# Weighing attention windows in pairs, with four buffers of turned weights and the row maximum in PSUM

## The edit

Windows are weighed two at a time, at every second step, into the two halves of bank 4, and one copy takes both out; the ninth window goes alone. The turned weights have four buffers in place of two. For windows 3 to 8 the negated row maximum is first written to PSUM bank 6 and is multiplied from there into SBUF.

```diff
+PT_BUFS = 4
...
+def weighed_at(g):
+
+    w = g - 3
+    return [w - 1, w] if w > 0 and w % 2 else [w] if w == NWIN - 1 else []
...
-        ex, pT, pr = (carve3(2, BANK) for _ in range(3))
+        ex, pr = (carve3(2, BANK) for _ in range(2))
+        pT = carve3(PT_BUFS, BANK)
...
-                pe.wait_ge(s["o_ok"], n + 1)
+                if w % 2 == 0:
+                    pe.wait_ge(s["o_ok"], n + 1)
                 for hp in range(PAIRS):
                     for h in range(2):
                         head = slice(hp * P + h * DH, hp * P + (h + 1) * DH)
-                        mm = pe.matmul(ps[h * DH:(h + 1) * DH, 4, hp * WIN:(hp + 1) * WIN], vtok[:, w, head],
-                                       pT[:, n % 2, head], start=True, stop=True, skip_group_check=True)
+                        out0 = (w % 2 * PAIRS + hp) * WIN
+                        mm = pe.matmul(ps[h * DH:(h + 1) * DH, 4, out0:out0 + WIN], vtok[:, w, head],
+                                       pT[:, n % PT_BUFS, head], start=True, stop=True, skip_group_check=True)
...
-                    if g >= 3:
-                        weigh(l, g - 3)
+                    for w in weighed_at(g):
+                        weigh(l, w)
...
-                act.wait_ge(s["o_ps"], n + 1)
-                act.copy(pT[:, n % 2, :], ps[:, 2 + n % 2, :]).then_inc(s["pt_ok"], 1)
+                if n >= PT_BUFS:
+                    act.wait_ge(s["o_ps"], n - PT_BUFS + 3)
+                act.copy(pT[:, n % PT_BUFS, :], ps[:, 2 + n % 2, :]).then_inc(s["pt_ok"], 1)
...
-                own.done(dve.tensor_reduce(m, ps[:, n % 2, :].rearrange("p (a j) -> p a j", j=P), AX, ALU.max,
+                raw_max = ps[:, 6, n % 2 * PAIRS:(n % 2 + 1) * PAIRS] if w > min(LATE_INV_AT) + 1 else m
+                own.done(dve.tensor_reduce(raw_max, ps[:, n % 2, :].rearrange("p (a j) -> p a j", j=P), AX, ALU.max,
                                            negate=True))
                 own.wait()
-                dve.tensor_tensor(m, m, qinv[:, w + 1, :], ALU.mult).then_inc(s["max_ok"], 1)
+                dve.tensor_tensor(m, raw_max, qinv[:, w + 1, :], ALU.mult).then_inc(s["max_ok"], 1)
...
-            def head_out(l, w):
-
-                dve.wait_ge(s["o_ps"], NWIN * l + w + 3)
-                dve.tensor_copy(oT[:, :, w * WIN:(w + 1) * WIN],
-                                ps[:, 4, 0:PAIRS * WIN].rearrange("p (a i) -> p a i", i=WIN)).then_inc(s["o_ok"], 1)
+            def head_out(l, windows):
+
+                w, k = windows[0], len(windows)
+                dve.wait_ge(s["o_ps"], NWIN * l + w + k + 2)
+                dve.tensor_copy(oT[:, :, w * WIN:(w + k) * WIN].rearrange("p a (s i) -> p a s i", i=WIN),
+                                ps[:, 4, 0:k * PAIRS * WIN].rearrange("p (s a i) -> p a s i", s=k, i=WIN))\
+                    .then_inc(s["o_ok"], k)
...
-                    if g >= 3:
-                        head_out(l, g - 3)
+                    if weighed_at(g):
+                        head_out(l, weighed_at(g))
```

## The computation

```python
def local_attention(q, k, v):                 # 8 heads of 64, windows of 64 queries
    bq = q.reshape(b, h, w, WINDOW, d) * QK_SCALE
    bk, bv = (look_around(bk), look_around(bv))   # the window before and the own one: 128 keys
    sim = jnp.einsum('bhwid,bhwjd->bhwij', bq, bk)
    sim = jnp.where(mask, -jnp.finfo(sim.dtype).max, sim)
    attn = jax.nn.softmax(sim, axis=-1)
    out = jnp.einsum('bhwij,bhwjd->bhwid', attn, bv)
...
for l in range(DEPTH):                        # DEPTH = 2
    x = x + o @ wo
    ...
    h = a * gelu(g)
    x = x + h @ w2 + b2
```

## The kernel as it stood

| what | value |
|---|---|
| time, median of 3 | 512.11 us (510.92 to 513.02) |
| the profiled execution's own time | 510.51 us |
| its span on the slowest core | 507.2 us |
| PE / DVE / ACT / POOL busy over the span | 79% / 84% / 68% / 68% |
| window 395 to 403 us (8 us): PE / DVE / ACT / POOL busy | 7.68 / 7.76 / 7.11 / 3.15 us |
| window 403 to 414 us (11 us): PE / DVE / ACT / POOL busy | 9.38 / 6.91 / 5.92 / 3.77 us |

### Its profile

How to read it: one execution, slowest core, us unless ns; L and a number is a source line. 1 busy time by engine, 2 the same in 40 slices (tenths; PEclk the granted TensorE clock), 3 DMA queues, 4 the chain that set the end, 5 groups by cost and what they waited for, 6 DMA issues and landing times.

```text
span 507.2 us, 7159 instructions; the slowest of 8 cores (504.3 to 507.2 us)
## 1 busy us (share of the span) xinstructions
PE 403.1 (79%) x2116; PEld 249.2 (49%) x2124; DVE 424.6 (84%) x766; ACT 346.6 (68%) x596; POOL 346.1 (68%) x269
## 2 busy tenths in 40 slices
PE   7899357777777777777777777788997988997986
PEld 4745334444444444444444444446555866556863
DVE  2747999999999999999999999966678957578853
ACT  2139668888888888888888888861456833535831
POOL 1260199999999999999999999971643423442320
PEclk9799659999999999999999999998899999998999
DMA  7801543343433433533334333100630000030000
GB/s 161 249 1 22 188 146 125 120 146 124 146 123 119 140 124 115 146 125 145 122 125 146 127 124 125 43 0 2 227 83 2 1 1 1 1 85 0 1 1 23
DMA packets 17032, 46.96 MB, mean 93 GB/s; under 512 B 2402, under 2 KB 5140, under 8 KB 16740
## 3 DMA queue, kind: packets, MB, share of 16 engines
q1 hardware_dynamic: 16532, 46.11, 28.2%
q0 software_dynamic: 176, 0.33, 0.4%
q10 hardware_dynamic: 288, 0.08, 0.1%
HBM read 44.11 MB, written 0.57 MB: 88 GB/s over the span
## 4 chain that ended last, share of the span: by engine, by line
DVE 35%; PE 26%; issue 21%; POOL 11%; DMA 3%; ACT 1%; DVEq 1%; SPq 0%; POOLq 0%; ACTq 0%
DVE arena L1179 13%; DVE arena L1188 11%; POOL arena L1491 9%; DVE arena L1171 4%; PE ps L629 3%; PE ps L688 3%; PE ps L630 2%; PE ps L637 2%; PE ps L426 2%; DMA ident<-in_k_ident 2%; PE ps L724 2%; PE ps L502 1%; PE ps L494 1%; DMA arena<-b_rows 1%; PE ps L698 1%
## 5 line engine op out<-in xcount | busy, mean ns | idle before, releaser
L1491 POOL TENSOR_TENSOR arena<-arena 128x836 f32<-128x836 f32 x128 | 248.6, 1966 | 26.7 <-DVE arena L1144 26.7
L1188 DVE TENSOR_TENSOR_SCAN arena<-ps,arena 128x580 f32<-128x580 f32 x128 | 181.9, 1421 | 2.4
L874 ACT ACTIVATE ps<-arena 128x1024 f32<-128x1024 f32 x128 | 143.2, 1119 | 40.7 <-DVE arena L1188 31.7
L568 PE MATMUL ps<-ident,arena 128*128 128x128 f32 x512 | 82.3, 284 | 71.2 <-DVE arena L1188 55.4
L575 PE MATMUL ps<-arena,ident 128*128 128x512 f32 x256 | 132.4, 599 | 0.1
L568 PEld LDWEIGHTS ps<-ident,arena 128*128 128x128 f32 x512 | 54.9, 143 | 133.6 <-DVE arena L1188 107.1
L884 ACT ACTIVATE arena<-ps,arena 128x256 f32<-128x256 f32 x256 | 105.1, 460 | 3.1 <-PE ps L568 3.1
L1179 DVE SCALAR_TENSOR_TENSOR arena<-ps,arena 128x444 f32<-128x444 f32 x128 | 76.1, 595 | 0.5 <-DVE arena L1171 0.5
L1543 POOL TENSOR_TENSOR arena<-arena 128x512 f32<-128x512 f32 x18 | 18.8, 1042 | 37.0 <-DVE arena L1336 37.0
L575 PEld LDWEIGHTS ps<-arena,ident 128*128 128x128 f32 x256 | 39.1, 193 | 0.9 <-ACT arena L884 0.9
L582 PEld LDWEIGHTS ps<-arena,ident 128*128 128x128 f32 x128 | 24.1, 188 | 31.1 <-issue 12.6
(11 more groups left out here) (198 smaller groups left out, 563.0 us busy)
## 6 DMA issues: line engine op xcount, KB each, us to landing
arena<-b_rows SPq DMA_DIRECT2D x64, 512.0 KB, 3.6
arena<-c_rows SPq DMA_DIRECT2D x8, 272.0 KB, 4.5
arena<-arena SPq DMA_DIRECT2D x4, 512.0 KB, 5.5
first_weights<-in_k_tables SPq DMA_DIRECT2D x1, 1280.0 KB
arena<-in_k_tables SPq DMA_DIRECT2D x1, 1280.0 KB
first_weights<-in_ffn_wqkv SPq DMA_DIRECT2D x1, 768.0 KB
arena<-in_ffn_wqkv SPq DMA_DIRECT2D x1, 768.0 KB
xT<-in_x SPq DMA_DIRECT2D x2, 256.0 KB, 4.8
```

What stands on the lines that cost most here:

```text
L568: mm = pe.transpose(bank[:, b * DI + m * P:b * DI + (m + 1) * P], hst[G % STATES][:, m, tokens], ident[:])
L874: act.activation(decay(m), steps[:, m, :], ACT.Exp, scale=A[:, m, G:G + 1]).then_inc(s["da_ok"], 1)
L1188: dve.tensor_tensor_scan(hst[G % STATES][:, m, :], decay(m)[:, WARM:], dBu[G % 3][:, m, WARM:], start[:, G % 2, m:m + 1], ALU.mult, ALU.ad ...
L1491: pool.tensor_tensor(dBu[G % 3][:, m, EARLY:], du[:, m, EARLY:], B_row[G % ROWS_B][:, EARLY:], ALU.mult)\
```

## Timing with the edit

Slower: a run takes 0.82% more time than it did.

The changed kernel takes 515.9 us (median of 4, 515.63 to 517.45) against 512.03 us of the kernel before (median of 4). The ratio is 1.0082, with a 95% interval of 1.0054 to 1.0111: slower by 0.8%. The profiled execution took 515.63 us, with a span of 513.5 us on core 1, the slowest.

What follows compares the result with a forecast made beforehand. TensorE and VectorE were both taken as full in the steady loop, with the tail's chain setting the end. 2 x 1.3 + 0.4 - 2 x 0.15 = +2.7 us gave 514.8 us, between 511.3 and 517.3 us.

Steps and rivals of the forecast that it cites:

- The tail's term: Tail of both attention loops: later last row sum and two windows weighed ahead of the norm's broadcast, +1.3 us each layer.
- the later row sum: Loop tail: copy out and last row sum start later by a 0.6 us group and the longer copy, together about +0.7 us.
- a second window weighed ahead of the broadcast: Loop tail, after the last turn: two windows instead of one weighed ahead of the norm's broadcast, +0.6 us more.
- The early pairs: First layer's loop: window 0's weighing moves from beside a 0.43 us TensorE idle into the full stretch, about +0.4 us once.
- The relief of VectorE: Six windows a layer: small multiply shortened, about 0.35 us less VectorE work each, at most 0.3 us per layer on the path.
- the strongest way to the other side: Loop from window 3: freed VectorE and fewer TensorE switches save 4.2 us against 2.7 more, giving 510.6 us; no separate chance.
- The 0.15 us a layer that was subtracted: Both loops: likely half of the at most 0.3 us path gain per layer from VectorE's relief, taken off the sum.

## Looking back

### Why the prediction was right, and short in its sum

**The outcome and its main cause.** Slower was forecast, 514.8 us within 511.3 to 517.3 us; measured were 515.9 us against 512.03 us. The main cause is the tail of each attention loop: with windows 4 and 5 weighed together, VectorE's copy out of the pair starts later and takes longer than the single copy did, the last row sum stands behind it, and all that follows waits for that sum; then two windows in place of one are weighed ahead of the broadcast of the norm. TensorE's longer wait for the sum also brings its clock down. From the matmul that makes the deviations for the norm to that broadcast the kernel before took 5.06 us on every core, the changed one 6.21 us at best and 6.50 and 6.69 us in the mean of the two layers. With the pairs kept and only the last row sum put ahead of that copy, the stretch took 5.20 us and the kernel 512.91 us; with windows 4 to 8 weighed singly it took 5.06 us, and the kernel 512.7 us. The cause that was forecast, the tail, is the one that the runs show; that the 2.7 us forecast came so near to the terms without the clock is in part luck, as the sum at the end shows.

**The tail's term, 1.3 us a layer.** It was put together from 0.7 us for the later row sum and 0.6 us for a second window weighed ahead of the broadcast. The trace has 0.69 us and 0.47 us, 1.16 us a layer: the mechanism held, the second part was a little too large. The 0.7 us were given as a group of 0.6 us weighed ahead of the copy and a longer copy. The copy starts 0.41 us later and holds the sum up 0.28 us longer: before, it had stood behind other work of VectorE, so that part of the second window's weighing was hidden.

**The early pairs, +0.4 us once.** It was forecast that window 0, weighed next to an idle place of TensorE before, would fall in the full stretch, the middle of the loop, where TensorE has next to no idle time. The trace shows it: TensorE's wait ahead of the next scores grew from 0.30 to 0.92 us where window 0 had been (the 0.43 us of the forecast are the idle time of the weight loads in that place), and the weighing one window later takes 1.15 us in place of 0.69 us. The shortest first loop went from 22.22 to 22.69 us, 0.47 us; with only the tail in pairs it was 22.22 us again. The second layer's loop did not become longer, 23.81 us before and 23.76 us after in the mean of the cores, as no cost was forecast there.

**The relief of VectorE, at most 0.3 us a layer.** The small multiply went from 0.53 to 0.16 us, as forecast. Alone in the kernel before, it gave 0.9991 (0.9970 to 1.0011) and a shortest loop of 22.23 us. VectorE was then busy for 6.93 in place of 7.76 us of 8 us in the full stretch, and TensorE for 7.66 in place of 7.68 us. So the strongest way to the other side, 4.2 us less from a shorter loop, did not come: TensorE's own instructions fill the 2.26 us of each window, and VectorE had only been equally full. The 0.15 us a layer that was subtracted did not show in the loop either.

**What the sum left out: the clock.** The prediction took the tail's matmuls at full clock. But TensorE's longest wait in the tail grew to 1.70 us, all of it for the last probabilities, where the longest had been 0.89 us, for those of the window before. Behind it the granted clock fell to the 1.2 GHz level on six of eight cores in each layer; the broadcast took up to 1.22 us there against 0.71 us. From the deviations' matmul to the first matmul of the next projection it takes 7.95 and 8.15 us in the two layers at full clock; the means of the cores lie 0.67 and 0.83 us above that, 1.5 us in all. With seven useless matmuls in that wait the clock held on every core and the kernel took 514.3 us, 1.6 us less than the changed one, though its tail took the same 6.21 us as the changed one's at full clock. The Trainium skill, in "TensorE: Matmul & The Clock Gate", section "Why this matters for your kernels", says to leave no idle gaps between bursts of matmuls, since the clock drops behind them. The trace agrees on the direction, a drop behind the gap and none with it filled, but its gap of 1.70 us is shorter than those of which that row warns; for this kernel the measurement decides.

**The sum again.** 2 x 1.16 for the waits, 0.47 for the early pairs and 1.5 for the clock make 4.3 us; 3.9 us were measured. The first two terms alone make 2.8 us, and the prediction's 2.7 us came so close to them because a tail term too large by 0.3 us and a relief of 0.3 us that was not there cancelled; what it lacks is the clock. The terms are means over the cores and the time is that of the slowest core, so no closer agreement can be asked. Spans of single executions also differ by where the clock rises at the start of the loop: before as after, the first loop differs by over 1 us between cores (22.22 to 23.48 and 22.69 to 24.77 us). Whether the change has a part in that spread was not tested.

### What to carry to other kernels

Pairing work to save instructions moves each first half to a later place in every engine's order. Follow it at the end of the pipeline, where there is no next window to hide it: ask which instruction stands behind the doubled copy, and put the one that releases the chain ahead of it (here that took the kernel from 515.9 to 512.91 us, though not below the 512.03 us of single windows). And when TensorE's wait on the path grows, look at the granted clock behind it, and count what the next matmuls would cost at the lower clock as a possible term of its own.

### What the runs showed of the hardware

- The clock fell behind a stretch with TensorE busy for 1.30 of 3 us, in which its single longest wait was 1.70 us, on most cores but not on all: the wait is 1.70 us in all sixteen tails of the profiled execution, and four of them (cores 1 and 6 in the first layer, 2 and 5 in the second) kept the full clock. The same instructions so take 6.21 to 6.89 us in the first layer and up to 7.49 us in the second. Why some cores were spared was not found out.
- The stretches at full clock repeat within 0.02 us over the cores, and where a kernel's edit leaves them alone also over the kernels (5.06, 6.21, 1.74, 1.94 us), so a change of 0.1 us on the path can be read from them although whole times spread by 2 us.
- The end of the program, from the first matmul of the projection behind the second tail on, took 16.69 us on most cores and up to 18.8 us on some, also in kernels whose tails kept the full clock (with TensorE's wait filled, and with windows 4 to 8 weighed singly). The cause was not found out.
